# An adaLN attention + FP4 feed-forward kernel on eight cores: holding back later loads at the start, and reading V of the first head pair back in two parts

## What was changed

Six edits. On SyncE, the loads of `ident`, `bpcol` and x slices 1 and 2 are issued only when modulation pieces 4 and 5 have landed. On GpSimd, `wqk` of pair 0 is loaded when piece 7 has landed, and that of pair 1 when x slice 2 has. On TensorE, in slice 0 alone, `norm(0)` stands behind the V products of token tile 1 and no longer ahead of them. V of pair 0 is read back in two parts: key tiles 0 to 27 once the stores of slice 6 have landed and `h` of slice 6 is made, ahead of the stores of slice 7; tiles 28 to 31 when the last stores have landed, ahead of the barrier. TensorE waits for the first part at the first key tile and for the second at key tile 28 of block 0. The read of the whole of V of pair 0 behind the barrier is gone.

```diff
@@ prog_sync
         for i in (4, 6):
             e.dma_start(wm[:, 2 * i:2 * (i + 1), :], wmod_in[:, 2 * i:2 * (i + 1), :]).then_inc(d_wm[i], 16)
+        e.wait_ge(d_wm[4], 16)
+        e.wait_ge(d_wm[5], 16)
         e.dma_start(ident[:], ident_in[:]).then_inc(d_id, 16)
         e.dma_start(bpcol[:], bproj_in[:]).then_inc(d_bp, 16)
         for s in range(1, 3):
...
+        def load_v_part(lo, hi):
+            for i in range(4):
+                e.wait_ge(d_vs[i], 16 * (hi // 4))
+            e.dma_start(vb[0][:, lo:hi, :], vscr[0][:, lo:hi, :]).then_inc(d_v[0], 16)
+
         for s in range(NSL):
             if s + 3 < NSL:
                 e.wait_ge(s_h, s + 1)
                 e.dma_start(xs[s % 3][:], xr[:, :, SL * (s + 3):SL * (s + 4)]).then_inc(d_x[s % 3], 16)
+            if s == NSL - 1:
+                e.wait_ge(s_h, NSL - 1)
+                load_v_part(0, KT - 4)
             for kt in range(4 * s, 4 * s + 4):
                 store_v(kt)
+        load_v_part(KT - 4, KT)
         barrier(e, 1)
-        for i in range(4):
-            e.wait_ge(d_vs[i], 16 * (KT // 4))
...
-        load_v(0)
         load_v(1)
@@ prog_gpsimd
         e.dma_start(wv_sb[:], wqkv_r[:, :, 2 * D:3 * D]).then_inc(d_wv, 16)
+        e.wait_ge(d_wm[7], 16)
         load_wqk(0)
+        e.wait_ge(d_x[2], 16)
         load_wqk(1)
@@ prog_tensor
-            norm(a)
+            if s > 0:
+                norm(a)
             value(4 * s + 1, 0)
             value(4 * s + 1, 1)
+            if s == 0:
+                norm(a)
@@ weigh
+            if b == 0 and kt == KT - 4:
+                e.wait_ge(d_v[0], 32)
             if kt == 0:
                 if b % NQS == 0:
-                    e.wait_ge(d_v[pp % 2], 16 * (pp // 2 + 1))
+                    e.wait_ge(d_v[pp % 2], 16 * (pp // 2 + (2 if pp % 2 == 0 and pp else 1)))
```

## The computation

```python
# x: (4, 4096, 1024); 16 heads of 64; hidden size 2816
mod = (silu(c) @ wmod).reshape(4, 6, 1, -1)
sa, ca, ga, sb, cb, gb = (mod[:, i] for i in range(6))
ga = (2 * (ga >= 0) - 1) * maximum(abs(ga), 0.25)      # gb in the same way
h = layernorm(x) * (1 + ca) + sa
q, k, v = split_heads(h @ w_qkv)
attn = softmax((q * 64 ** -0.5) @ k.T)
x = x + ga * ((attn @ v) @ w_proj + b_proj)
h = layernorm(x) * (1 + cb) + sb
# fp4: blocks of 16, scale max/6, values rounded to the E2M1 grid
x = x + gb * fp4_linear(silu(fp4_linear(h, w_gate)) * fp4_linear(h, w_up), w_down)
```

## The kernel as it stood

| | |
|---|---|
| time, median of 3 runs | 2105.4 us (2101.86 to 2107.13) |
| the profiled execution | 2102.04 us, span 2100.5 us on its slowest core, core 5 |
| spans of the 8 cores | 2086.7 to 2100.5 us |
| PE busy | 1773.2 us (84%) |
| DVE busy | 1581.7 us (75%) |
| ACT busy | 1416.8 us (67%) |
| DMA | 215.10 MB, mean 102 GB/s |

### One profiled run, no edit

How to read it: one execution, slowest core, us unless ns; L and a number is a source line. 1 busy time by engine, 2 the same in 40 slices (tenths; PEclk the granted TensorE clock), 3 DMA queues, 4 the chain that set the end, 5 groups by cost and what they waited for, 6 DMA issues and landing times.

```text
span 2100.5 us, 31649 instructions; the slowest of 8 cores (2086.7 to 2100.5 us)
## 1 busy us (share of the span) xinstructions
PE 1773.2 (84%) x10416; PEld 625.9 (30%) x10416; DVE 1581.7 (75%) x1713; ACT 1416.8 (67%) x1504; POOL 75.0 (4%) x111
## 2 busy tenths in 40 slices
PE   0499789999999999999999984785877895887878
PEld 0144323233232332323323221232332332332333
DVE  1788378777686876868778668757799999996891
ACT  2666389999999999999999995965632322321310
POOL 0000000000000000000000000000000000000001
PEclk9799899999999999999999997998999998998998
DMA  9655455321322313232122281110333342343333
GB/s 252 147 128 132 91 178 183 73 90 42 97 72 57 112 49 90 72 77 92 37 92 72 70 248 46 37 46 0 124 117 100 120 141 81 120 136 110 116 120 130
DMA packets 122796, 215.10 MB, mean 102 GB/s; under 512 B 68368, under 2 KB 68496, under 8 KB 118544
## 3 DMA queue, kind: packets, MB, share of 16 engines
q1 hardware_dynamic: 89376, 140.73, 21.6%
q0 software_dynamic: 32688, 68.16, 11.9%
q10 hardware_dynamic: 576, 4.19, 0.6%
HBM read 186.98 MB, written 34.47 MB: 105 GB/s over the span
## 4 chain that ended last, share of the span: by engine, by line
PE 53%; DVE 17%; DVEq 12%; ACT 7%; DMA 5%; issue 4%; SPq 1%; ACTq 1%; POOLq 0%; another core or an unknown queue 0%
PE s_ps L1265 13%; PE pv_ps L1283 11%; PE aux L1198 11%; PE sm_ps L1296 6%; PE v_ps L1183 5%; ACT pb L649 5%; DVEq L1107 3%; DVEq L1076 3%; DVE qt L1106 3%; DMA xs<-x 2%; DVE qt L1109 2%; DVE qa L1091 2%; DVEq L1092 2%; PE pj_ps L1347 1%; DVE qa L1075 1%
## 5 line engine op out<-in xcount | busy, mean ns | idle before, releaser
L649 ACT ACTIVATE pb<-s_ps,negc 128x1024 bf16<-128x1024 f32 x1024 | 1049.2, 1127 | 59.0 <-PE s_ps L1267 49.7
L1265 PE MATMUL s_ps<-qb,kb 64*128 64x512 bf16 x1024 | 393.5, 384 | 38.3 <-ACT pb L649 30.8
L1267 PE MATMUL s_ps<-qb,kb 64*128 64x512 bf16 x1024 | 397.2, 388 | 0.0
L1283 PE MATMUL pv_ps<-pb,vb 128*64 128x512 bf16 x2048 | 320.0, 392 | 43.0 <-DVE so L949 25.6
L1198 PE MATMUL aux<-h,wqk 128*128 128x512 bf16 x768 | 282.3, 388 | 0.0
L688 ACT ACTIVATE qa<-qt 128x2048 bf16<-128x2048 f32 (+1 forms) x32 | 57.7, 1804 | 220.3 <-DVE qt L1094 220.3
L1296 PE MATMUL sm_ps<-pb,ones 128*32 128x512 bf16 x2048 | 205.3, 391 | 0.0
L1390 PE MATMUL dn_ps<-h2q,wgu 128*128 128x512 bf16 x704 | 162.6, 387 | 39.2 <-DVE hq L1125 22.0
L1265 PEld LDWEIGHTS s_ps<-qb,kb 64*128 64x128 bf16 x1024 | 94.8, 93 | 305.2 <-issue 303.4
L1198 PEld LDWEIGHTS aux<-h,wqk 128*128 128x128 bf16 x768 | 72.5, 96 | 206.1 <-issue 194.8
L738 DVE TENSOR_REDUCE wqs<-wtile 128x256 f32<-128x2048 f32 (+2 forms) x34 | 120.5, 3544 | 17.2 <-DMA wq_dr<-wout 15.9
(11 more groups left out here) (142 smaller groups left out, 2331.7 us busy)
## 6 DMA issues: line engine op xcount, KB each, us to landing
wgu<-wq_dr SPq DMA_DIRECT2D x44, 1024.0 KB, 5.1
wd<-wq_dr SPq DMA_DIRECT2D x41, 512.0 KB, 4.3
xs<-x SPq DMA_DIRECT2D x8, 2048.0 KB, 12.4
wtile<-wmod POOLq DMA_DIRECT2D x16, 1024.0 KB, 5.9
wq_dr<-wout SPq DMA_DIRECT2D x32, 512.0 KB, 3.1
wtile<-wgate POOLq DMA_DIRECT2D x11, 1024.0 KB, 7.0
wtile<-wup POOLq DMA_DIRECT2D x11, 1024.0 KB, 8.0
wtile<-wdown POOLq DMA_DIRECT2D x10, 1024.0 KB, 6.7
```

The source lines that it names most:

```text
L649: e.activation(pbuf[G % NPB][:], s_ps[G % 2][:], AF.Exp, bias=negc[pp % 2][:], scale=0.125).then_inc(s_E, 1)
L1265: e.matmul(s_ps[G % 2][:, 0:512], kb[u][0:64, P * kt:P * (kt + 1)], qb[u][0:64, QS * qs:QS * (qs + 1)], start=True, stop=True, tile_positi ...
L1267: e.matmul(s_ps[G % 2][:, 512:1024], kb[u][64:128, P * kt:P * (kt + 1)], qb[u][64:128, QS * qs:QS * (qs + 1)], start=True, stop=True, tile ...
L1283: i = e.matmul(pv_ps[64 * hi:64 * hi + 64, :], vb[pp % 2][:, kt + u, 64 * hi:64 * hi + 64], pbuf[(G + u) % NPB][:, QS * hi:QS * (hi + 1)], ...
```

## Measured

New time over old: 0.9974, so close to no change.

Over nine runs each the change takes 0.9974 of the time of before (95% interval 0.9961 to 0.9986): 0.26% faster, about 5.5 us of 2103.7 (2.9 to 8.2). 22 us were forecast, and the time lies outside the forecast range; a change within 0.3% had been given a chance of 0.04.

What follows compares the result with a forecast made beforehand. The prediction took the start and the barrier turn to be bound by transfers, and TensorE to run gapless through stage 1 after its first-tile wait. 6 + 3.5 + 12.5 = 22 us off 2105.4 gave 2083 us, range 2075 to 2094.

Steps and rivals of the forecast that it cites:

- the read of V behind the barrier: End of stage 1: first product with V moves from 269.0 to near 256; 12.5 us counted as gain.
- The barrier: End of stage 1: opens near 253, some 3.3 us later, once the last store has landed and the small read is issued.
- The start: First loads: less sharing of the DMA engines lets products and first normalisation start 6 us earlier.
- The moved norm: Stage 1, first tile: V products of tile 1 ahead of TensorE's 4.9 us wait for squares save about 3.5 us.
- The strongest way to the other side: Start: slices 1 and 2 land 15 to 20 us late, later barrier, V gain halved: about 2112 us; chance of slower 0.02.

Runs made afterwards that it cites:

- V alone: The kernel before with only the two-part read of V; held-back first loads and moved norm(0) undone: 2102.78 us, ratio 0.9992.

## Review

### Why the prediction was wrong: a second wait stood behind the one that was removed

**The main cause.** The prediction took the read of V behind the barrier, which ended in a wait of TensorE, as 12.5 us on the path. The read did leave the path: the first product with V came at 253.2 us instead of 264.3 (means of the eight cores). But from the last V eviction of stage 1, where its last tile is copied out of PSUM, to the copy of attention block 1, the second of 32, only 1.1 us went (84.3 to 83.2 us). In the same stretch VectorE waited for the first modulation tile that GpSimd loads behind the barrier; its product started at 267.7 us before and at 266.4 after. VectorE works in order, so the first K tile of the next head pair was evicted and squared behind it, and TensorE, which needs the squares for a norm in the middle of block 0, stood for them: 0.9 us in the mean of the cores before, 8.7 after (10.4 on the slowest core). TensorE's wait for V, a mean of 12.4 us, was gone, but 7.8 came back as this wait, and 2.8 as a later barrier. Two chains ended almost together, one through V and one through VectorE, and the change cut one. Five kernels show it, by that stretch; the tiles are the modulation tiles:

| | tiles loaded behind the barrier | tiles loaded ahead of it |
|---|---|---|
| V read whole behind the barrier | 84.3 us | 82.2 us |
| V read in two parts | 83.2 us (the change), 82.8 us (V alone) | 72.2 us |

With both cures 12.1 us went, and the kernel took 0.9944 of the time of before. That V was waited for, and that its read would leave the path, was right. The step that failed was to take the longest wait of the chain, 12.5 us, for the distance to the next limit: cut alone, it gave 1.1 to 1.5 us. That both cures together come close to 12.5 is in part chance. The prediction read the slowest core, where TensorE waited 16.1 us for V; in the mean of the cores the first product with V came only 9.4 us nearer to the last V eviction (17.1 to 7.7 us), and the rest came with VectorE, which was early as well. The chain of waits shows only what ended last. The second wait stood in the trace of before: VectorE's 21.9 us for `wtile<-wmod` on core 0, and on the same core 1.7 us of TensorE's wait for the squares, on top of 8.6 us for V.

Why the tile comes so late was not taken apart. GpSimd issues the key/query weights of pair 2 just ahead of it, in the same queue (at 251.3 and 253.0 us on core 7), and the kernel that cured the wait put the tiles ahead of both the barrier and these weights.

**The barrier.** That it would open some 3.3 us later, since the last store must land and the small read be issued first, was nearly right: the first exponential followed the last V eviction by 4.7 us instead of 1.9, so 2.8 later.

**The start.** The prediction wanted 6 us from holding back x slice 1 and the key/query weights. The first normalisation came 1.3 us later instead (66.8 to 68.1, means), and with these edits undone 1.7 us earlier than in the change. The step that failed was to count bytes in flight as bytes that compete. With `wv` and the key/query weights behind it held back as well, the first cast of x came at 37.1 us instead of 52.2, and with these weights alone held further at 49.8: `wv` was what x slice 0 and modulation piece 4 shared the engines with. The held-back loads had been issued behind x slice 0 (slice 1, same issuing engine) or behind `wv` (key/query weights, same issuing engine). When slice 0 landed, the GpSimd queue had moved this (packets, MB, share of the engines), core 5 of before at 51.8 us, and core 7 of after at 53.4:

```profile
q0 software_dynamic: 1653, 2.25, 26.2%
```

```profile
q0 software_dynamic: 2515, 2.47, 30.3%
```

`wv` is 2.10 MB of it. So of the key/query weights 0.15 MB had moved before, and 0.37 MB in the change, though it issues them later. The Trainium skill, page "DMA: Bandwidth & Descriptors", section "Queues, rings and completion order", states that on each DMA engine descriptors are consumed in ring order, and that an engine goes round-robin between the queue rows that have work. The runs agree for the loads of before: holding back what stood second in its row gained nothing, and holding back the head of the other row, with what stood behind it, gained 15 us. One thing the runs show does not follow from it: issued late, at 33 us, the first half of the key/query weights landed within 1.5 us of `wv`, and issued early 8 us or more behind it. Around the landing of slice 0 the engines had less to do, as core 7 shows, first before, then after (stretch in us, ..., DMA share, GB/s):

```profile
50.00:55.00 5.00, 1.15 (x3) 0.43 (x4) 3.12 (x2) 3.60 (x1) 0.00 (x0) 1.00 1.04 258
```

```profile
50.00:55.00 5.00, 0.00 (x0) 0.00 (x0) 1.57 (x1) 1.58 (x1) 0.00 (x0) 1.00 0.69 142
```

Before, slice 1 filled the engines while the last pieces landed; in the change they ran at 0.69. Slice 1 landed no later for it. What made slice 0 later is the key/query weights of pair 0, as far as the runs tell: held until x slice 0 had landed, the first cast came 2.4 us earlier than in the change. Why they weigh more when issued at 33 us than at 12 is open.

**The moved norm.** 3.5 us were predicted from putting V products ahead of TensorE's wait for the squares of tile 0. From the first normalisation to the last V eviction took 180.4 us before and 177.4 after, 3.0 us less; the two kernels that differ in the moved norm alone took 179.8 and 177.8, 2.0 less. So the size was nearly right, but not for the reason given. On every core the wait of 4.9 us became waits of 1.4 and 2.1 us, for the squares of the first and of the second tile, so only 1.3 us of waiting went. Most of the rest is TensorE's clock. Behind the wait of 4.9 us its granted clock stood at the lower of its two levels (1.2 of 2.4 GHz) for some 7 us on all eight cores; in the change it stayed up behind the wait of 1.4 us everywhere, and fell behind that of 2.1 us on three cores of eight, for some 3.5 us (seven of eight with the start undone). Core 5, before and then after (stretch in us, PE and other engines' busy us, PEclk, DMA share, GB/s):

```profile
96.00:101.00 5.00, 5.00 (x16) 1.73 (x14) 4.85 (x6) 2.19 (x4) 0.00 (x0) 0.50 0.01 3
```

```profile
96.00:101.00 5.00, 5.00 (x25) 2.27 (x24) 4.85 (x7) 2.15 (x4) 0.00 (x0) 1.00 0.07 15
```

Before, the 16 products of V behind the wait took 6.3 us on this core, where such a group takes 3.5 at the upper level.

**The sum.** By the copy of block 1, on the mean of the cores: +1.3 (start), -3.0 (norm), -1.1 (V) make -2.8 us, and 331.5 went to 328.7. The mean span fell by 4.3. From the copy of block 1 to that of the last block took 1027.2 us before and 1025.8 after, and 1025.8 to 1028.4 over all eight kernels, so the other 1.5 us are within what that stretch varies by. The strongest way to the other side, slices 1 and 2 landing 15 to 20 us late, did not come: slice 1 landed at 65.0 to 71.2 us on the eight cores, against 66.8 to 71.4 before, and VectorE waited for it on four cores, 1.1 us at most.

### What to carry to other kernels

Before pricing the removal of a wait, list what every other engine waits for in the same stretch, and follow each of these waits to the next place where the bound engine needs it: what can be won is the distance to the second chain, not the length of the first. Look at all cores for it; one on which the removed wait happens to be short shows what comes next. A short wait of TensorE can cost more than its length: see what clock it was granted behind it. And to make a load land earlier, hold back what heads the other queue, not what already stands behind the load in its own; the held one then has to have the time to land, or the gain moves on to the next slice.

### What the runs showed of the hardware that was not expected

With `wv` (2 MB as bf16) and the key/query weights behind it held back, the first cast of x came 15.1 us earlier (52.2 to 37.1), 28% on core 7 (51.4 to 37.0). Yet the bytes that this core had been sent by then are only a fifth fewer (13.2 MB before, 10.6 with `wv` held). The trace counts bytes written: `wv`, 1024 by 1024 values, stands in it as 2048 KB. The GpSimd queue's loads read float32 and write bf16; an estimate by bytes read, with its 2.3 MB counted twice, gives 15.4 and 10.6 MB, 31% fewer, which is near the gain in time. In the stretch of 24 to 36 us of before, core 7, the three queues moved (packets, MB, share of the engines' time; q0 is GpSimd's, q1 SyncE's, q10 ScalarE's):

```profile
q0 software_dynamic: 483, 0.99, 47.7%
q1 hardware_dynamic: 477, 0.98, 32.4%
q10 hardware_dynamic: 136, 0.94, 22.8%
```

Per byte written the converting load took half as much again as the plain one of SyncE on this core (a third to a half on the eight), and on this core twice what that of ScalarE took; per byte read it took no more than either here. So the price of a converting load was near that of the bytes that it reads.

The first modulation tile, 1 MB, took 16 to 17 us from its issue behind the barrier on the slowest cores, whether the whole of V of pair 0 or an eighth of it was read beside it (first product at 267.7 and 266.4 us, means). The median of all sixteen such loads is 5.8 us on core 0 of before. In both kernels the key/query weights of pair 2 stood ahead of it in its queue, and V of pair 1 was read beside it.
